# Key and value projections of two chunks at a time, with 64-row tiles side by side, and the looks of a chunk in one place

**Profile.** The page is one execution under the profiler, slowest core; times in us unless marked ns, Lnnn a source line. Parts: engine busy times, 40 slices in busy tenths (PEclk is TensorE's granted clock), DMA queues, the critical chain, the costliest instruction groups (busy, mean ns, idle before and its releaser), DMA issues.

```text
span 430.6 us, 9065 instructions
## 1 busy us (share of the span) xinstructions
PE 416.5 (97%) x3595; PEld 338.3 (79%) x3595; DVE 323.4 (75%) x598; ACT 239.4 (56%) x452; POOL 175.7 (41%) x103
## 2 busy tenths in 40 slices
PE   9899999999999999999999899999899999999997
PEld 7688766666677887877666666477689999999997
DVE  4678628888967869658999667458459899998883
ACT  4766365444555454454444656434657867777651
POOL 1456004888665665726888678803200000000000
PEclk9999999999999999999999999999999999999999
DMA  7992000000000000000000000599001645650000
GB/s 237 236 268 77 0 2 2 2 1 2 2 2 2 0 2 2 0 21 32 2 2 0 2 2 2 182 306 381 7 2 49 216 152 209 209 207 2 2 2 25
DMA packets 18345, 30.63 MB, mean 71 GB/s; under 512 B 2368, under 2 KB 13888, under 8 KB 18304
## 3 DMA queue, kind: packets, MB, share of 16 engines
q1 hardware_dynamic: 18176, 29.79, 21.7%
q0 software_dynamic: 128, 0.26, 0.3%
HBM read 29.79 MB, written 0.26 MB: 70 GB/s over the span
## 4 chain that ended last, share of the span: by engine, by line
PE 88%; DVE 4%; DMA 4%; ACT 2%; issue 1%; POOL 1%; SPq 0%; DVEq 0%; POOLq 0%
PE bank L1339 14%; PE bank L1324 12%; PE bank L1233 10%; PE bank L1222 9%; PE bank L1553 6%; PE bank L1558 6%; PE bank L1554 6%; PE bank L1243 5%; DMA raw<-ctxT 4%; PE bank L1576 3%; PE bank L1575 3%; PE bank L1578 3%; PE bank L1417 2%; DVE ering L932 1%; PE bank L1365 1%
## 5 line engine op out<-in xcount | busy, mean ns | idle before, releaser
L888 DVE TENSOR_REDUCE mx<-bank 128x1 f32<-128x512 f32 (+1 forms) x144 | 87.5, 658 | 22.4 <-PE bank L1243 22.1
L932 DVE TENSOR_TENSOR ering<-bank,mb 128x512 f32<-128x512 f32 (+1 forms) x128 | 79.2, 663 | 23.9 <-PE bank L1324 19.2
L695 ACT ACTIVATE ering<-ering 128x512 f32<-128x512 f32 (+1 forms) x128 | 74.2, 614 | 26.3 <-DVE ering L932 26.2
L561 POOL TENSOR_TENSOR esum<-esum,ering 128x1024 f32<-128x1024 f32 (+1 forms) x32 | 74.4, 2326 | 15.3 <-ACT ering L695 12.4
L561 POOL TENSOR_TENSOR esum_odd<-esum_odd,ering 128x1024 f32<-128x1024 f32 (+1 forms) x26 | 60.9, 2344 | 28.0 <-ACT ering L695 26.6
L1339 PE MATMUL bank<-ering,v 128*64 128x256 f32 (+1 forms) x560 | 68.7, 386 | 2.0 <-ACT pvs L709 2.0
L1324 PE MATMUL bank<-qh,ks 64*128 64x256 f32 (+1 forms) x560 | 64.2, 289 | 0.9 <-DVE ering L932 0.8
L648 ACT ACTIVATE ks<-bank 128x512 fp32r<-128x512 f32 (+1 forms) x36 | 20.9, 579 | 72.0 <-PE bank L1233 72.0
L1339 PEld LDWEIGHTS bank<-ering,v 128*64 128x64 f32 (+1 forms) x560 | 37.2, 136 | 25.2 <-issue 5.2
L1324 PEld LDWEIGHTS bank<-qh,ks 64*128 64x128 f32 (+1 forms) x560 | 48.0, 184 | 10.4 <-issue 7.9
L1553 PE MATMUL bank<-xh,gu_l 128*128 128x256 f32 x180 | 47.2, 284 | 0.0
(11 more groups left out here) (212 smaller groups left out, 886.0 us busy)
## 6 DMA issues: line engine op xcount, KB each, us to landing
wgu<-exp_wgu SPq DMA_DIRECT2D x8, 1408.0 KB, 6.2
wd<-exp_wd SPq DMA_DIRECT2D x8, 640.0 KB, 7.4
wdt_s<-wdT SPq DMA_DIRECT2D x3, 1024.0 KB, 9.7
raw<-ctxT SPq DMA_DIRECT2D x3, 512.0 KB, 7.4
wgu<-base_wgu SPq DMA_DIRECT2D x1, 1408.0 KB, 5.9
raw<-ctxT SPq DMA_DIRECT2D x5, 256.0 KB, 8.0
wd<-exp_wd SPq DMA_DIRECT2D x16, 64.0 KB, 7.2
wd<-base_wd SPq DMA_DIRECT2D x1, 640.0 KB, 9.2
```

The costliest lines, as they stand in the source:

```text
L561: pool.tensor_tensor(acc_e, acc_e, ering[n % RING][0:r, :, part, :], ALU.add).then_inc(summed, 1)
L695: act.activation(e, e, ACT.Exp, scale=XD ** -0.5).then_inc(e_ready, 1)
L888: dve.tensor_reduce(mx[:, k, c:c + 1], bank_at["look", p, c, k][:, 0:keys_of(c)], AX_X, ALU.max).then_inc(pr_max, 1)
L932: dve.tensor_tensor(ering[u % RING][0:r, h, 0:n, :], bank_at["scores", u, h][0:r, 0:n * T].rearrange("p (n t) -> p n t", n=n), top_of, ALU ...
```

**Timings so far.**

| what | before |
| --- | --- |
| median time (3 runs) | 431.34 us (431.21 to 431.49) |
| time of the profiled execution | 432.55 us |
| span in the profile | 430.6 us |
| PE (TensorE matmul) busy | 416.5 us, 97% of the span |
| DVE (VectorE) busy | 323.4 us, 75% |
| ACT (ScalarE) busy | 239.4 us, 56% |
| POOL (GpSimd) busy | 175.7 us, 41% |
| granted TensorE clock, mean | 1.0 of full speed |

**Reference program.**

```python
prompt_ctx = prompt @ w_prompt                  # 64 keys
img_ctx = x @ w_img                             # 256 keys
ctx = concatenate([context, prompt_ctx, img_ctx])   # 4096 + 64 + 256 keys of 192 channels
k = ctx @ w_k                                   # 192 -> 8 heads x 64
v = ctx @ w_v
sim = einsum('bhid,bhjd->bhij', q, k) * 64 ** -0.5
attn = softmax(sim)
out = einsum('bhij,bhjd->bhid', attn, v) @ w_out + b_out
```

**Modification.** The steps 1, 3, 5 and 7 of a pair now project two chunks of keys each and step 8 one; the steps 0, 2, 4 and 6 project none. Value groups are taken two at a time, in five steps. For a double projection, the fifth term of both chunks takes the high part of the 64 channels alone, as a 64-row matmul on one half of the rows; to that end odd chunks (and the last) have their high part on the lower half and the other even ones on the upper half. The four looks of a chunk stand together behind the first unit of scores of a step; the last step has those of two chunks, the second behind the sums over values. `DIRECT` has other units, and the context comes in with one transfer per chunk for the 64 channels.

```diff
-DIRECT = {p * NU + 2 * g for p in (0, 2) for g in (1, 3, 5, 7)}
+DIRECT = {p * NU + j for p in (0, 2) for j in (4, 8, 12, 16, 17)}
+VORDER = [0, 2, 1, 3, 4, 6, 5, 7, 8, 10, 9, 11, 12, 14, 13, 15, 16, 17]
+VALUES_AT = {(1, 4): ((0, 2), (1, 3)), (1, 6): ((4, 6), (5, 7)), (1, 8): ((8, 10), (9, 11)), (2, 0): ((12, 14), (13, 15)),
+             (2, 2): ((16,), (17,))}
+KEYS_AT = {1: (8, 0), 3: (1, 2), 5: (3, 4), 7: (5, 6), 8: (7,)}
+LOOKS_AT = [((), ()), *((((c, 0), (c, 1)), ()) for c in (8, *range(6))), (((6, 0), (6, 1)), ((7, 0), (7, 1)))]
...
+def rest_rows(c):
+
+    hi, lo = slice(0, REST), slice(REST, P)
+    return (hi, lo) if c & 1 or c == NCH - 1 else (lo, hi)
...
-                for part in range(2):
-                    rows = P if part == 0 else REST
-                    sp.dma_start(raw[0:rows, a:b, part, :],
-                                 ctxT[part * P:part * P + rows, a * CHUNK:b * CHUNK].rearrange(
-                                     "p (c k) -> p c k", k=CHUNK)).then_inc(raw_in[i], 16)
+                sp.dma_start(raw[:, a:b, 0, :],
+                             ctxT[0:P, a * CHUNK:b * CHUNK].rearrange("p (c k) -> p c k", k=CHUNK)).then_inc(raw_in[i], 16)
+                for c in range(a, b):
+                    sp.dma_start(raw[rest_rows(c)[0], c, 1, :],
+                                 ctxT[P:D_CTX, c * CHUNK:(c + 1) * CHUNK]).then_inc(raw_in[i], 16)
...
                 for g in range(NCH):
                     u = p * NU + 2 * g
                     if p + 1 < PAIRS:
-                        keys_hi(p + 1, next_chunk(g))
+                        for c in new_keys(g):
+                            keys_hi(p + 1, c)
                     if u:
                         exp_unit(u - 1)
...
                     if ahead:
-                        keys_lo(p + 1, next_chunk(g))
-                    if ahead and p and g == 0:
-                        look_max(p + 1, next_chunk(g), 0)
-                        look_max(p + 1, next_chunk(g), 1)
+                        for c in new_keys(g):
+                            keys_lo(p + 1, c)
                     if u not in DIRECT:
                         sub_unit(u)
-                    if ahead and not (p and g == 0):
-                        look_max(p + 1, next_chunk(g), 0)
-                        look_max(p + 1, next_chunk(g), 1)
+                    if ahead:
+                        for c, qt in new_looks(g, 0):
+                            look_max(p + 1, c, 2 * qt)
+                            look_max(p + 1, c, 2 * qt + 1)
...
-                    sub_unit(u + 1)
+                    if u + 1 not in DIRECT:
+                        sub_unit(u + 1)
...
+                if len(gs) > 1:
+                    for n in range(2):
+                        for i, g in enumerate(gs):
+                            jt = VG[g][0] + n
+                            o, keys = part(i, jt)
+                            hi = rest_rows(jt // 4)[0]
+                            ins = mm(o, cr[hi, keys], wvrl[hi, cols], start=False, stop=(n == 1))
+                            if n == 1:
+                                ins.then_inc(vp_done, 1)
...
+            def keys(p, *cs):
+
                 cols = slice(p * P, (p + 1) * P)
-                ps = bank_free("keys", p, c)
-                terms = ((wk1h, c1h), (wk1h, c1l), (wk1l, c1h), (wkrh, cr), (wkrl, cr))
-                for t, (s, m) in enumerate(terms):
-                    ins = mm(ps[:, 0:w], s[:, cols], m[:, chunk], start=(t == 0), stop=(t == len(terms) - 1))
-                ins.then_inc(kp_done, 1)
+                for c in cs:
+                    w, chunk = keys_of(c), slice(c * CHUNK, c * CHUNK + keys_of(c))
+                    ps = bank_free("keys", p, c)
+                    terms = ((wk1h, c1h), (wk1h, c1l), (wk1l, c1h), (wkrh, cr), (wkrl, cr))[:6 - len(cs)]
+                    for t, (s, m) in enumerate(terms):
+                        ins = mm(ps[:, 0:w], s[:, cols], m[:, chunk], start=(t == 0), stop=(t == 4))
+                    if len(cs) == 1:
+                        ins.then_inc(kp_done, 1)
+                if len(cs) > 1:
+                    for c in cs:
+                        w, chunk, hi = keys_of(c), slice(c * CHUNK, c * CHUNK + keys_of(c)), rest_rows(c)[0]
+                        mm(bank_at["keys", p, c][:, 0:w], wkrl[hi, cols], cr[hi, chunk], start=False, stop=True).then_inc(kp_done, 1)
...
-                    if ahead:
-                        keys(p + 1, next_chunk(g))
-                    for i in new_values(p, g):
-                        values(1, i)
+                    if ahead and new_keys(g):
+                        keys(p + 1, *new_keys(g))
+                    for gs in new_values(p, g):
+                        values(1, *gs)
                     scores(u)
                     if ahead:
-                        looks(p + 1, next_chunk(g), 0)
+                        for c, qt in new_looks(g, 0):
+                            looks(p + 1, c, qt)
...
                     if u and (ahead or g == 0):
                         attend_chunk(*before(p, g))
                     if ahead:
-                        looks(p + 1, next_chunk(g), 1)
+                        for c, qt in new_looks(g, 1):
+                            looks(p + 1, c, qt)
                     scores(u + 1)
```

More of the change, by code:

```diff
@@ L78, in unit, with vplace, new_keys, new_looks @@
     return range(2 * j, min(2 * j + 2, JT)), rows_of(2 * j)
-def new_values(p, g):
[L83 to L89, removed]
+VORDER = [0, 2, 1, 3, 4, 6, 5, 7, 8, 10, 9, 11, 12, 14, 13, 15, 16, 17]
[3 more added lines that the diff above has]
+LOOKS_AT = [((), ()), *((((c, 0), (c, 1)), ()) for c in (8, *range(6))), (((6, 0), (6, 1)), ((7, 0), (7, 1)))]
+def new_values(p, g):
+    return VALUES_AT.get((p, g), ())
+def vplace(half, g):
+    return VORDER.index(g) if half else g
+def new_keys(g):
+    return KEYS_AT.get(g, ())
+def new_looks(g, part):
+    return LOOKS_AT[g][part]
+def rest_rows(c):
+    hi, lo = slice(0, REST), slice(REST, P)
+    return (hi, lo) if c & 1 or c == NCH - 1 else (lo, hi)
 def before(p, g):
@@ L375, in perceiver @@
                 if ahead:
-                    takes(("keys", p + 1, next_chunk(g)), klo, place(p + 1, next_chunk(g)) + 1)
-                for i in new_values(p, g):
-                    takes(("values", 1, i), vp_out, len(VG) + i + 1)
+                    for c in new_keys(g):
+                        takes(("keys", p + 1, c), klo, place(p + 1, c) + 1)
+                for gs in new_values(p, g):
+                    for i in gs:
+                        takes(("values", 1, i), vp_out, len(VG) + vplace(1, i) + 1)
                 takes_scores(p * NU + 2 * g)
                 if ahead:
-                    takes_looks(p + 1, next_chunk(g), 0)
+                    for c, qt in new_looks(g, 0):
+                        takes_looks(p + 1, c, qt)
                 if p and g == 0:
@@ L386, in perceiver @@
                 if ahead:
-                    takes_looks(p + 1, next_chunk(g), 1)
+                    for c, qt in new_looks(g, 1):
+                        takes_looks(p + 1, c, qt)
                 takes_scores(p * NU + 2 * g + 1)
@@ L540, in _ @@
                 pool.wait_ge(c1lo, c + 1)
-                pool.tensor_tensor(cr[REST:P, cols], raw[0:REST, c, 1, :], cr[0:REST, cols].bitcast(F32),
+                hi, lo = rest_rows(c)
+                pool.tensor_tensor(cr[lo, cols], raw[hi, c, 1, :], cr[hi, cols].bitcast(F32),
                                    ALU.subtract).then_inc(crlo, 1)
@@ L617, in context_hi @@
                 if c < NCH - 1:
-                    act.wait_ge(raw_in[[a <= c < b for a, b in RAW].index(True)], 32)
-                    first, rest = raw[:, c, 0, :], raw[0:REST, c, 1, :]
+                    i = [a <= c < b for a, b in RAW].index(True)
+                    act.wait_ge(raw_in[i], 16 * (1 + RAW[i][1] - RAW[i][0]))
+                    first, rest = raw[:, c, 0, :], raw[rest_rows(c)[0], c, 1, :]
                 else:
@@ L623, in context_hi @@
                 act.activation(c1h[:, cols], first, ACT.Copy).then_inc(chi, 1)
-                act.activation(cr[0:REST, cols], rest, ACT.Copy).then_inc(chi, 1)
+                act.activation(cr[rest_rows(c)[0], cols], rest, ACT.Copy).then_inc(chi, 1)
             weights_hi(0)
@@ L633, in values_out @@
                 a, b = VG[g]
-                act.wait_ge(vp_done, half * len(VG) + g + 1)
+                act.wait_ge(vp_done, half * len(VG) + vplace(half, g) + 1)
                 if half == 0:
@@ L721, in _ @@
                         sums_out(p - 1)
-                    for i in new_values(p, g):
-                        values_out(1, i)
+                    for gs in new_values(p, g):
+                        for i in gs:
+                            values_out(1, i)
                     exp_unit(u)
@@ L867, in context_lo @@
                 dve.wait_ge(chi, 2 * c + 2)
```

(51 more changed lines are left out.)

**Effect.** Run time went up by 2.1%.

The kernel became slower: 440.3 us in the median (439.79 to 441.12, 4 runs) against 431.28 us, a ratio of 1.0212 with a 95% interval of 1.0192 to 1.0231. That is 9.0 us more than before, where 2.7 us less was forecast (428.6 us), and above the range of 425.8 to 432.4.

The account below looks back on a forecast made before the run. TensorE was taken to set the pace where the change acts: 431.3 us, less 4.8 saved on TensorE, plus 2.1 of new waits, gave 428.6 us, 8 times in 10 between 425.8 and 432.4.

Parts of the forecast that it names:

- TensorE's own saving: On TensorE over the pairs that still project ahead: about 4.8 us less, all of it on the path.
- For the keys: Key projections: fifth terms side by side remove four key terms per pair, 0.83 us, so 2.5 us in three pairs.
- For the values: Value projections: fifth terms side by side remove 16 value terms of 0.12 us each, 1.9 us.
- priced a change at 0.1 us: On TensorE, passing from full 128-row tiles to 64-row ones costs about 0.1 us more than the next start.
- six changes of tile fewer: On TensorE: steps without keys run from scores into scores, paired values bring changes; about six fewer, 0.6 us saved.
- two new direct units: On TensorE: the two new small direct units add about 0.2 us.
- The new wait: After double key projections: 0.3 us or so in most of eight double steps, about 2 us with boundaries between pairs.
- the chain that the prediction named: Behind a double projection: ten VectorE operations, a copy and an exponential, about 7.4 us against TensorE's 6.6, before the second unit's sums.
- Where relief was expected: Wait expected in the double steps of pairs 0 and 2, where no relief comes from values; no size given for relief.
- The way to the other side: Chain binds in full, 0.8 us in each of eight double steps, and copied-sum waits grow: 434.1 us; slower given 0.25.
- The waits for the copied sums: On TensorE, two of about 1 us before; in the slower case each grows by 0.6 us behind double key copies.

**Why the prediction was wrong.**

**The main cause.** With the fifth terms of two key chunks side by side at the end, both chunks are finished together. ScalarE's copy and VectorE's subtraction of the first chunk, which could run under the second chunk's matmuls, begin about 1.1 us later than with each chunk finished in its turn, and TensorE then stands at the looks for the first chunk's bank. With full 128-row fifth terms, each chunk finished in its turn, the kernel took 434.9 us instead of 440.3; with the same full terms both put at the end it took 438.3. So the order of completion is worth 3.5 us, and the side-by-side tiles as a whole about 5 of the 9 us lost.

The distance from sums to sums over two steps in pair 0 tells it apart (start to start in each trace):

| kernel | two steps, us | ratio to before |
| --- | --- | --- |
| before | 11.30 | 1 |
| one chunk per step, rest as after | 11.32 | 1.0064 |
| double projections, full terms in turn | 11.48 | 1.0088 |
| double projections, full terms at the end | 11.85 | 1.0170 |
| after: side by side at the end | 12.03 | 1.0212 |
| after, looks split again | 12.13 | 1.0193 |

**TensorE's own saving (forecast 4.8 us).** For the keys, 2.5 us of it, the size was right: from the first term of a double projection to the second start of the scores behind it the kernel after takes 2.48 us and the one with full terms 2.72, a saving of 0.24 us where 0.23 was forecast. For the values it was wrong: eight tiles in one step were forecast to gain four terms of 0.12, 0.48 us, and gained 0.11 (5.10 against 5.21 us, from the first value term to the second start of the scores behind), so about 0.4 us in the four such steps instead of 1.9. TensorE's timeline of the kernel after, between two groups of values:

```profile
137.87 0.28 PE L1257 MATMUL bank<-wv1h,c1l 128*128 128x256 f32 x1
137.99 0.28 PE L1257 MATMUL bank<-wvrh,cr 128*128 128x256 f32 x1
138.19 0.50 PE L1266 MATMUL bank<-wvrl,cr 64*128 64x256 f32 x4
138.63 0.39 PE L1257 MATMUL bank<-wv1h,c1h 128*128 128x256 f32 x1
138.85 0.28 PE L1257 MATMUL bank<-wv1l,c1h 128*128 128x256 f32 x1
```

Between 137.99 and 138.85 lie 0.86 us for two full starts and four 64-row ones; six full starts would be 0.72. The two tiles of a pair start within 0.004 us of each other, so two pairs take the place of two full terms and save 0.24 us. But each change of tile costs twice: the next start comes after 0.21 us where 0.12 is usual, and the first matmul behind the change holds TensorE for 0.22 us (138.63 to 138.85) where 0.12 is usual. Two changes cost about 0.38 us. Of the two groups of a step only the second gains, since the scores behind it have 64-row tiles anyway. The prediction had priced a change at 0.1 us, about half of what these starts show. Its other two terms, six changes of tile fewer and two new direct units, were not measured by themselves.

The Trainium skill says in "TensorEngine Tiling (Array Packing)", under Key Properties, that changing the tiling mode drains TensorE. The trace fits that, with about 0.19 us for each change.

**The new wait (forecast 0.3 us or so in most of eight double steps, 2 us in all).** This is the step that failed most. The prediction let one chain bind in one place: behind a double projection VectorE has ten operations to do (two key subtractions, a unit's two, four looks, two more), 7.4 us with a copy ahead and an exponential behind against 6.6 of TensorE, and the sums over values of the next step wait for them. The traces show two waits, both at the looks, which come sooner.

The first is not VectorE's load. It stands in the step of the projection, where looks and what follows take 1.25 us to the sums (88.85 to 90.10) instead of 0.56 with full terms in turn, 0.69 us more; VectorE had been idle for 1.71 us before the subtraction that TensorE waits for (0.46 to 1.74 us over the double steps). It has this size in nine of the twelve double steps, in pair 1 too, and 0.37 us in the first, 6.6 us in all; in the other two, the first of pairs 1 and 2, a wait of 0.8 to 0.9 us for the copied sums follows it.

The second is the chain that the prediction named. In the next step the looks take 1.13 us (93.76 to 94.89), about 0.57 more than they need, as their second pair waits for the unit's subtraction that VectorE reaches only behind the four looks. It stands in two steps of pair 0 and, with almost 1 us, in two of pair 2, 3.1 us in all, and it stays at about 3.2 us with full terms in turn.

In these two steps of pair 0 that is 1.26 us, and 0.13 more before the first look; less some 0.66 us that TensorE saves there (0.24 by the fifth term, the rest about what two changes of tile fewer give), the distance grew from 11.30 to 12.03 us, 0.73 us where the prediction's terms made it a little shorter. The prediction never went round the ring of banks: seven uses back from the fourth look lie the keys of the first chunk, and in the next step the second unit of scores.

**Where relief was expected.** The values of pair 1 were to hide the wait there. They stand in other steps than the projections, so the steps with a double projection took 7.23 to 7.26 us there too, against 6.65 to 6.82 with full terms in turn. The second wait they do hide: in the steps with values the looks take 0.66 us. In pair 2 it is worse than in pair 0, 12.44 us for two steps: a reciprocal of 0.54 us stands between the looks and the next unit's subtraction on VectorE, and the look that waits for that subtraction is shown idle for 0.72 us instead of 0.30.

**The way to the other side.** The prediction gave 434.1 us for the case that the chain binds in full. Its direction was that of the result, but it had only the chain on VectorE and not the larger wait for the first chunk's bank; the result lies 6.2 us above it. The waits for the copied sums, two of 2.0 us together before, became three of 2.7 us.

**What mattered little.** The context's transfers by chunk, put alone into the kernel before, gave a ratio of 0.9993 (0.9982 to 1.0005), the four looks of a chunk together, alone, 1.0020 (1.0004 to 1.0035), about 1 us. Splitting the looks again in the kernel after gave 440.5 us: the wait went to the sums over values, where TensorE sat idle for 0.80 us until the exponentials came.

**What stays open.** With one chunk of keys per step and everything else as after, the kernel still took 434.3 us, 2.8 us (0.64%) above before. Its trace has the largest new waits late in pair 1 and in pair 2 (0.58 to 1.60 us each). About 1 us of the loss may be what the looks together cost alone; how the rest falls on the direct units, the paired values and the steps at the border of the pairs was not tried. Nor are 434.9 us with full terms in turn and 434.3 us with single keys told apart: their intervals overlap.

The Trainium skill says in "TensorEngine Tiling (Array Packing)", under PSUM Bottleneck, that tiling speeds up TensorE but not the evacuation of PSUM. This case agrees: TensorE's double key projection became 0.24 us shorter and the kernel slower, since the copy (1.09 us for two) and the subtraction (1.29 us for two) that empty its banks became no shorter and began later.

**What to carry to other kernels.**

When two accumulations are merged so that they share their last step, ask who consumes the first: its consumer now starts with the second's, and the pipeline behind loses the overlap. A saving on an engine that is 97% busy counts only if the next engines release its buffers as early as before; walk the ring of buffers use by use, with the release that each use waits for, instead of comparing sums of work. Small tiles side by side need a neighbour that already has their tile: ahead of scores in 64-row tiles a pair saved a whole full term (0.24 us), between full tiles two pairs lost 0.14 us to the two changes of tile.

**What the runs showed of the hardware.**

- Two 64-row matmuls side by side start within 0.004 us of each other and, where the tile does not change, hold TensorE as long as one full matmul: 0.23 us for 512 columns (two pairs of looks start at 107.35 and 107.59 us in the kernel after), 0.12 for 256.
- A change between full tiles and 64-row tiles costs about 0.19 us, also where nothing waits: the next start comes after 0.21 us instead of 0.12, and the first matmul in the new tile holds TensorE for 0.10 us more (0.22 for 256 columns; 0.34 for the pair of 512 at 87.67). So four 64-row value terms between full ones cost 0.62 us with their two changes (0.86 from 137.99 to 138.85, less two full starts of 0.12), and four full terms 0.48.
